# Expert pairs of a mixture-of-experts block in two visits of TensorE in place of three

**Profiler page.** How to read it: one execution, slowest core, us unless ns; L and a number is a source line. 1 busy time by engine, 2 the same in 40 slices (tenths; PEclk the granted TensorE clock), 3 DMA queues, 4 the chain that set the end, 5 groups by cost and what they waited for, 6 DMA issues and landing times.

```text
span 707.8 us, 8884 instructions
## 1 busy us (share of the span) xinstructions
PE 668.3 (94%) x3218; PEld 464.7 (66%) x3218; DVE 365.3 (52%) x702; ACT 288.6 (41%) x552; POOL 185.3 (26%) x174
## 2 busy tenths in 40 slices
PE   4899688999998899999999999999999999999997
PEld 3666455767676667888665665666666666668875
DVE  3778677678687886764224222122132243225755
ACT  3445775666657543322324333232232252323231
POOL 1254475645627200000022222222222222110000
PEclk9799888999999999999999999999999999999999
DMA  7770200000222006304788888787799887716311
GB/s 274 247 249 0 77 16 31 15 31 30 75 90 106 28 1 228 144 1 181 258 274 272 273 271 273 256 291 261 246 343 311 273 276 253 230 22 238 119 55 65
DMA packets 50295, 118.27 MB, mean 167 GB/s; under 512 B 6904, under 2 KB 11084, under 8 KB 50252
## 3 DMA queue, kind: packets, MB, share of 16 engines
q1 hardware_dynamic: 45388, 109.31, 43.3%
q0 software_dynamic: 4864, 8.40, 5.4%
HBM read 100.87 MB, written 18.91 MB: 169 GB/s over the span
## 4 chain that ended last, share of the span: by engine, by line
PE 59%; DVE 4%; ACT 2%; issue 2%; POOL 1%; DMA 0%; DVEq 0%; POOLq 0%; ACTq 0%
PE bank L1692 26%; PE bank L1704 12%; PE bank L1747 11%; PE bank L1764 6%; PE bank L1735 2%; ACT xsH L866 1%; PE bank L1795 1%; PE bank L1753 1%; DVE prod L1227 1%; DVE xres L1265 1%; POOL ho L640 1%; ACT ytmp L917 1%; POOL xres L648 1%; DVE prodL L1229 0%; DVE egu L1329 0%
## 5 line engine op out<-in xcount | busy, mean ns | idle before, releaser
L1692 PE MATMUL bank<-xsH,wguH 128*128 128x512 f32 x352 | 143.4, 407 | 1.4 <-DVE xsL L1219 1.0
L1692 PE MATMUL bank<-xsL,wguH 128*128 128x512 f32 x352 | 137.6, 391 | 0.0
L1692 PE MATMUL bank<-xsH,wguL 128*128 128x512 f32 x352 | 137.3, 390 | 0.0
L1227 DVE TENSOR_TENSOR prod<-bank,silu 128x512 f32<-128x512 f32 x38 | 26.2, 690 | 111.6 <-PE bank L1692 91.8
L1692 PEld LDWEIGHTS bank<-xsH,wguH 128*128 128x128 f32 x352 | 66.3, 188 | 26.1 <-issue 11.1
L1704 PE MATMUL bank<-wdH,prodH 128*128 128x512 f32 x176 | 73.5, 418 | 6.5 <-DVE prodL L1229 4.4
L1747 PE MATMUL bank<-egu,xeT 128*64 128x352 f32 x512 | 79.3, 462 | 0.0
L698 POOL DMA_INDIRECT expert_sums<-ye,slot_to x32 | 48.9, 1528 | 115.5 <-DMA expert_sums<-ye,slot_to 89.7
L880 ACT ACTIVATE prodH<-prod 128x512 fp32r<-128x512 f32 x38 | 24.0, 631 | 127.8 <-DVE prod L1227 127.8
L1692 PEld LDWEIGHTS bank<-xsL,wguH 128*128 128x128 f32 x352 | 66.1, 188 | 14.6
L1692 PEld LDWEIGHTS bank<-xsH,wguL 128*128 128x128 f32 x352 | 66.3, 188 | 12.8 <-issue 0.7
(11 more groups left out here) (220 smaller groups left out, 998.2 us busy)
## 6 DMA issues: line engine op xcount, KB each, us to landing
egu<-in_L_ffn_Wg_dram SPq DMA_DIRECT2D x32, 704.0 KB, 5.6
egu<-in_L_ffn_Wu_dram SPq DMA_DIRECT2D x32, 704.0 KB, 7.5
ed<-in_L_ffn_Wd_dram SPq DMA_DIRECT2D x32, 512.0 KB, 4.9
h2T<-in_L_wmod_dram SPq DMA_DIRECT2D x6, 1024.0 KB, 9.0
ed<-in_L_ffn_Wd_dram SPq DMA_DIRECT2D x32, 192.0 KB, 5.7
h_rows<-ho SPq DMA_DIRECT2D x16, 256.0 KB, 2.0
expert_sums<-ye SPq DMA_DIRECT2D x16, 256.0 KB, 8.8
out_dram<-xres SPq DMA_DIRECT2D x16, 256.0 KB, 2.1
```

What stands on the lines that cost most here:

```text
L1227: v.tensor_tensor(to[:, :], uB[:, :], silu[:, :], ALU.mult).then_inc(prod_ok, 1)
L1692: ins = mm.matmul(bk[:, :], l[f][:, w, c, :], r[:, c, :], start=(k == 0), stop=(k == 3 * C - 1))
```

**Starting point.**

| what | value |
|---|---|
| time, median of 3 runs (lowest, highest) | 710.15 us (709.39, 710.7) |
| profiled execution: time, span | 709.6 us, 707.8 us |
| TensorE (PE) busy over the span | 668.3 us, 94% |
| granted TensorE clock, mean | 0.98 |
| PE busy, stretch 330 to 430 us, 430 to 530 us, 530 to 630 us | 99.90, 100.00, 99.72 us |
| DMA share, same stretches | 0.79, 0.84, 0.74 |
| ScalarE (ACT) busy, same stretches | 36.70, 28.94, 33.48 us |
| gate and up products of the pairs, L1747, 512 matmuls | 79.3 us |
| down products of the pairs, L1764, 192 matmuls | 44.8 us |
| turns of token rows (L1735, 64) and of gated rows (L1753, 48) | 12.0 us; 6.1 + 4.4 us |

**Reference program.**

```python
probs = jax.nn.softmax(x @ Wr, axis=-1)
topw, topi = jax.lax.top_k(probs, K)
...
shared = silu(x @ Wsg) * (x @ Wsu) @ Wsd
shared = shared * jax.nn.sigmoid(x @ Wse)
...
xe = jnp.zeros((E, CAP, h), x.dtype).at[sel, posc].add(x[tok] * valid[:, None])
g = silu(jnp.einsum('ech,ehf->ecf', xe, Wg))
u = jnp.einsum('ech,ehf->ecf', xe, Wu)
ye = jnp.einsum('ecf,efh->ech', g * u, Wd)
y_pair = ye[sel, posc] * (w * valid)[:, None]
out = shared.at[tok].add(y_pair)
```

**Modification.** The three visits of a pair become two. Visit A does the down products of pair j-1 and then the gate and up products of pair j; visit B turns the gated rows of pair j and then the token rows of pair j+1. The stages are 34 in place of 49, over the same 62 places. The gated rows are now turned into the bank of the down products (`eyB`) and have semaphores of their own (`ep_full`, `ep_taken`), so the turn waits until ScalarE has read the last pair's result from that bank (`ye_ok`). On ScalarE the result of pair j-1 is written out ahead of the silu of pair j in the same place.

```diff
...
@@ -427,10 +427,10 @@
         PAIRS_FROM = (6, 8)
         PLACES = [(u, k) for u in range(PAIRS_FROM[0], MERGE + 1) for k in range(2 * PARTS[UNITS[u][0]] + GT)
                   if (u, k) >= PAIRS_FROM]
-        STAGES = 3 * NP + 1
+        STAGES = 2 * NP + 2
         stages_at = {}
         for s in range(STAGES):
-            stages_at.setdefault(PLACES[s * len(PLACES) // STAGES], []).append(divmod(s - 1, 3))
+            stages_at.setdefault(PLACES[s * len(PLACES) // STAGES], []).append(divmod(s - 1, 2))
 
 
 
@@ -701,7 +701,7 @@
 
                 def fetch_rows(j):
                     if j:
-                        pool.wait_ge(et_full, 2 * j - 1)
+                        pool.wait_ge(et_full, j)
                     gp.indirect_dma_start(xg[:, :], None, h2_dram[:, :],
                                           bass.IndirectOffsetOnAxis(slot_tok[:, j:j + 1], axis=0)).then_inc(xg_in, 16)
 
@@ -880,7 +880,7 @@
                     a.activation(prodH[f][:, :], src[:, :], ACT.Copy).then_inc(phi_ok, 1)
 
                 def pair_rows(j):
-                    act.wait_ge(et_full, 2 * j + 1)
+                    act.wait_ge(et_full, j + 1)
                     a.activation(xeT[:, :, :], etB[:, :].rearrange("p (c m) -> p c m", c=C), ACT.Copy).then_inc(et_taken, 1)
 
                 def pair_silu(j):
@@ -890,10 +890,10 @@
                     a.activation(esilu[:, :], egB[:, 0:F], ACT.Silu).then_inc(esilu_ok, 1)
 
                 def pair_turned(j):
-                    act.wait_ge(et_full, 2 * j + 2)
+                    act.wait_ge(ep_full, j + 1)
                     for c, (lo, n) in enumerate(FC):
-                        ins = a.activation(epT[0:n, c, :], etB[0:n, c * P:(c + 1) * P], ACT.Copy)
-                    ins.then_inc(et_taken, 1)
+                        ins = a.activation(epT[0:n, c, :], eyB[0:n, c * P:(c + 1) * P], ACT.Copy)
+                    ins.then_inc(ep_taken, 1)
 
                 def pair_out(j):
                     act.wait_ge(ey_full, j + 1)
@@ -919,12 +919,13 @@
                 def pair_stages(u, k):
                     for j, stage_ in stages_at.get((u, k), []):
                         if stage_ == 0:
-                            pair_silu(j)
-                        elif stage_ == 1:
-                            pair_turned(j)
+                            if j:
+                                pair_out(j - 1)
+                            if j < NP:
+                                pair_silu(j)
                         else:
                             if j >= 0:
-                                pair_out(j)
+                                pair_turned(j)
                             if j + 1 < NP:
                                 pair_rows(j + 1)
 
@@ -1385,7 +1386,7 @@
                     dve.wait_ge(esilu_ok, j + 1)
                     dve.wait_ge(eu_full, j + 1)
                     if j:
-                        dve.wait_ge(et_full, 2 * j)
+                        dve.wait_ge(ep_full, j)
                     v.tensor_tensor(eprod[:, :], euB[:, 0:F], esilu[:, :], ALU.mult).then_inc(eprod_ok, 1)
 
                 def join(i):
@@ -1404,7 +1405,7 @@
 
                 def pair_stages(u, k):
                     for j, stage_ in stages_at.get((u, k), []):
-                        if stage_ == 0:
+                        if stage_ == 0 and j < NP:
                             pair_prod(j)
 
                 for t in range(STEPS):
@@ -1729,14 +1730,14 @@
                 def pair_rows(j):
                     pe.wait_ge(xg_in, 16 * (j + 1))
                     if j:
-                        pe.wait_ge(et_taken, 2 * j)
+                        pe.wait_ge(et_taken, j)
                     rows_v = xg[:, :].rearrange("s (p c) -> s c p", c=C)
                     for c in range(C):
                         ins = mm.transpose(etB[:, c * P:(c + 1) * P], rows_v[:, c, :], ident[:, :])
                     ins.then_inc(et_full, 1)
 
                 def pair_gate_up(j):
-                    pe.wait_ge(et_taken, 2 * j + 1)
+                    pe.wait_ge(et_taken, j + 1)
                     if j:
                         pe.wait_ge(eprod_ok, j)
                     for w, (bk, landed, full) in enumerate(((egB, gt_in, eg_full), (euB, up_in, eu_full))):
@@ -1749,15 +1750,17 @@
 
                 def pair_turned(j):
                     pe.wait_ge(eprod_ok, j + 1)
+                    if j:
+                        pe.wait_ge(ye_ok, j)
+                    else:
+                        pe.wait_ge(tab_ok, 3)
                     for c, (lo, n) in enumerate(FC):
-                        ins = mm.transpose(etB[0:n, c * P:(c + 1) * P], eprod[:, lo:lo + n], ident[:, :])
-                    ins.then_inc(et_full, 1)
+                        ins = mm.transpose(eyB[0:n, c * P:(c + 1) * P], eprod[:, lo:lo + n], ident[:, :])
+                    ins.then_inc(ep_full, 1)
 
                 def pair_down(j):
                     pe.wait_ge(dn_in, 64 * (j + 1))
-                    pe.wait_ge(et_taken, 2 * j + 2)
-                    if j:
-                        pe.wait_ge(ye_ok, j)
+                    pe.wait_ge(ep_taken, j + 1)
                     for c, (lo, n) in enumerate(FC):
                         for e in range(2):
                             side = slice(e * CAP, (e + 1) * CAP)
@@ -1767,12 +1770,13 @@
                 def pair_stages(u, k):
                     for j, stage_ in stages_at.get((u, k), []):
                         if stage_ == 0:
-                            pair_gate_up(j)
-                        elif stage_ == 1:
-                            pair_turned(j)
+                            if j:
+                                pair_down(j - 1)
+                            if j < NP:
+                                pair_gate_up(j)
                         else:
                             if j >= 0:
-                                pair_down(j)
+                                pair_turned(j)
                             if j + 1 < NP:
                                 pair_rows(j + 1)
 
```

More of the change, by code:

```diff
@@ L270, in build @@
          prod_ok, phi_ok, plo_ok, d_full0, d_full1, d_used0, d_used1, xs_ok, x_acc, zero_ok, zero_sent, hot_used,
-         xg_in, et_full, et_taken, eg_full, eu_full, esilu_ok, eprod_ok, ey_full, ye_ok, added,
+         xg_in, et_full, et_taken, ep_full, ep_taken, eg_full, eu_full, esilu_ok, eprod_ok, ey_full, ye_ok, added,
          gt_in, up_in, dn_in, y_in0, y_in1, y_in2, y_in3, y_in4, y_read, final_ok, out_done) = sems(
@@ L276, in build @@
              "prod_ok phi_ok plo_ok d_full0 d_full1 d_used0 d_used1 xs_ok x_acc zero_ok zero_sent hot_used "
-             "xg_in et_full et_taken eg_full eu_full esilu_ok eprod_ok ey_full ye_ok added "
+             "xg_in et_full et_taken ep_full ep_taken eg_full eu_full esilu_ok eprod_ok ey_full ye_ok added "
              "gt_in up_in dn_in y_in0 y_in1 y_in2 y_in3 y_in4 y_read final_ok out_done")
```

**Effect.** The kernel needs nearly the same time, 0.49% less.

| what | before | after |
|---|---|---|
| time, median of 5 runs (lowest, highest) | 710.68 us (709.39, 711.28) | 705.93 us (705.46, 710.13) |
| ratio to before, 95% interval | | 0.9951 (0.9936 to 0.9966) |
| profiled execution: time, span | 709.6, 707.8 us | 705.57, 703.8 us |
| TensorE busy over the span | 668.3 us | 662.6 us |
| start of the first gate and up products to start of the last down products | 623.45 - 338.86 = 284.59 us | 619.43 - 338.95 = 280.48 us |

The change made the kernel faster by half a per cent, 0.9951 of the time before. The span of the profiled execution fell by 4.0 us, and the fifth row shows where: 4.1 us in the stretch of the pairs, nothing behind it.

The account below looks back on a forecast made before the run. TensorE was taken to bound the stretch of the pairs. Visits of 7.73 and 0.90 us make 8.63 us a pair against 8.82, 0.19 us less, 3.0 us over 16 pairs: 707.0 us expected, between 704.8 and 710.2 us.

Parts of the forecast that it names:

- TensorE bounds the stretch: Where the pairs run: TensorE is busy 99.7 to 100 us of every 100, so stages cost what they hold up.
- no product goes away but only entries and exits: TensorE's visits for a pair: the change takes away entries and exits only, saving 0.19 us for each pair.
- the down products ride on the entry and exit that gate and up pay already: Visit A: 5.08 us for gate and up plus some 2.65 us for down, an estimated 7.73 us.
- the down products, joined to gate and up: Visit A: they add some 2.65 us, a little under the 2.80 us of their own busy time for each pair.
- the four token turns, joined to the gated rows: Visit B: about 0.14 us each, 0.56 us, joining the three gated turns' 0.34 us: 0.90 us.
- The sum for a pair: TensorE's visits A and B together: 7.73 + 0.90 = 8.63 us, against 8.82 us before.
- the saving at 0.19 us: TensorE's two visits for a pair: 0.19 us less for each pair, 3.0 us over 16 pairs.
- The old visit of 3.40 us: Before the change, down products with the turn of the token rows: 3.86 - 0.46 = 3.40 us.
- nothing on the weight loads: Weight loading during the pairs: weights get the same period, a little shorter, 3.65 places in place of 3.80; no cost added.
- the forecast of 3.0 us: Whole stretch of the pairs: 0.19 us less for each, 3.0 us over 16, all on TensorE and the path setting the end.
- The prediction's main way to a slower kernel: ScalarE's result writes waiting for adds (17.9 us): if half reach TensorE, about 716 us; slower overall had chance 0.13.
- The end did move along with TensorE, as forecast: Kernel end: last down products keep their place, 60 of 62, so the adds and joins move with TensorE.

**Why the prediction held in time and sign, and where its sum was off.**

**The cause of the gain.** A visit is the place where an expert pair's work interrupts TensorE's stream of shared matmuls, and its cost is the time from the start of the last shared matmul ahead to the start of the second one behind, less two of the stream's steps of 0.23 us. The kernel took 0.9951 of its time before because the down products and the next pair's gate and up products, both with weights of 64 columns, share one entry from and one exit to the shared expert's matmuls, whose weights have 128: together they cost 7.66 us, apart 5.08 + 2.93 = 8.01 us. Fifteen times 0.35 us are 5.3 us. With that half of the change alone, and the token rows turned behind the products, the ratio was 0.9949 (0.9929 to 0.9968) and the stretch of the pairs (from the first gate and up products to the last down products) 280.45 us, against 280.48 us with the whole change and 284.59 us before. With only the turns of gated rows and token rows joined it was 284.47 us.

**What the prediction had right.** It held that TensorE bounds the stretch, that no product goes away but only entries and exits, and that the down products ride on the entry and exit that gate and up pay already. The runs bear that out. It did not see that only the narrow products pay a toll.

**What an entry and exit costs.** It is not leaving the shared expert's stream that costs. The three turns of gated rows, weights of 128 columns, entered and left for 0.34 us in all, about 0.11 us a turn, and four more cost 0.48 or 0.49 us, whether they stood behind the gated rows, behind the down products or behind the gate and up products. With the four token turns put between the down products and the gate and up products, in undisturbed visits they cost 0.84 us in place of 0.48, though the number of visits and the f32 type were the same. The toll of 0.35 us goes with each round trip between weights of 64 and of 128 columns. The Trainium skill, page "TensorEngine Tiling (Array Packing)", section "Key Properties", says "Changing tiling mode (not just tile) drains the TensorE"; the visits here agree with a toll at such a change, 0.35 us for going over and back, and whether it is a drain they do not show.

**The terms that were mis-sized.** The prediction put the down products, joined to gate and up, at 2.65 us; they added 7.66 - 5.08 = 2.58 us. It put the four token turns, joined to the gated rows, at 0.14 us each, 0.56 us in all. No run shows that figure: they added 0.82 - 0.34 = 0.48 us, 0.12 us each, and the three gated turns that it read itself, 0.34 us with entry and exit, already pointed below 0.14. The sum for a pair was thus put at 8.63 us and measured 8.48, and the saving at 0.19 us, little more than half of the 0.35 us measured. The old visit of 3.40 us was never divided into down products and token turns, so the prediction could not say which half of the change saves. The busy time of the down products, 2.80 us, would not have divided it either: alone they cost 2.93 us, as the last visit of the kernel before shows. Last, the saving was counted for 16 pairs, while fifteen visits join two pairs' products.

**The step that was left out: loading.** The prediction put nothing on the weight loads, since they get the same period, a little shorter. In the mean that is so (from one pair's gate and up products to the next pair's 17.7 us in place of 18.4), but not in each interval: with two visits a pair over the same places, two joined visits stood only 13.3 us apart, and there a 768 KB load of shared weights was queued ahead of the pair's gate and up weights. TensorE waited 1.82 us for the up weights, and that visit cost 9.70 us, 2.0 us more than the others. With the shared load queued behind those weights the wait went, the stretch of the pairs fell by 2.0 us to 278.45 us and the ratio to 0.9918 (0.9897 to 0.9939).

**The sum.** 5.3 us saved less 2.0 us waited makes 3.3 us; one visit before the change had also cost 0.36 us more than its like. That is 3.6 of the 4.1 us by which the stretch of the pairs became shorter; where the remaining 0.5 us come from stays open. That the forecast of 3.0 us came so close was luck in part: its two errors, a saving too small and a wait left out, pulled in opposite directions.

**The other side.** The prediction's main way to a slower kernel was that ScalarE writes a pair's result only when the adds of the pair before have landed, and that this would hold up TensorE. It did not happen: those waits summed to 14.8 us in place of 17.9, and though the longest grew from 3.7 to 6.3 us, none of TensorE's waits goes back to them. The end did move along with TensorE, as forecast: 84.37 us from the last down products to the end, against 84.35.

**What to carry to other kernels.**

Price a visit from the stream that it interrupts, from the last matmul ahead to the second one behind, and find one visit of each kind alone before a combined one is divided; here such a visit stood at the end of the kernel before, and its 2.93 us shows that the four token turns behind the down products cost 0.48 us, no more than elsewhere, so that joining them to other turns had little to save. Where small products with narrow weights are put between matmuls with full-width weights, gather the narrow ones and don't put a full-width turn between them. When stages are gathered and their order in the queue stays, look at the shortest interval between two of them, not at the mean, and at what is queued ahead of the load that it needs: gathering the products also brought their loads together, those of down and gate weights from at least 5.3 us apart to 2.4.

**What was not expected of the hardware.**

Seven turns with 128 columns could be put into a stream of 128-column matmuls at 0.11 to 0.12 us each with no toll that can be seen, although they are f32 and the stream float32r; one round trip to 64 columns cost 0.35 us, three times a turn. The weight loads of the two kinds stand differently in the trace after the change (start and duration in us, PEld the weight load), first a visit A, then a visit B:

```profile
442.00 0.20 PEld L1767 LDWEIGHTS bank<-ed,epT 128*64 128x64 f32 x4 [0.35 <-issue]
454.82 0.47 PEld L1758 LDWEIGHTS bank<-ident,eprod 128*128 128x128 f32 x3
```

The narrow weights start to load together with their first product, 0.32 us behind the start of the last shared matmul, where the stream's step is 0.23 us. The weights of the turns start to load at 454.82 us, 0.01 us behind the start of the last shared matmul and 0.23 us ahead of the first turn. The 0.09 us more at the entry are a part of the toll; the rest lies in the visit and at its exit.

And the 768 KB queued ahead made the difference between a wait of 1.82 us and none, in an interval of 13.3 us.
